# Attention's side work dealt anew over the twelve slots of a sequence, with x and oT in two buffers

### What is the reference?

```
B, T, D = 16, 256, 192; 12 heads of 16
x = layernorm(h)
q, k, v = split(x @ qkv_w.T + qkv_b)
rel_pos = clip(s - t, -16, 16) + 16
attn = softmax((q @ k + q @ rel_pos_emb[rel_pos]) / 4)
h = h + (attn @ v) @ out_w.T + out_b
```

### What was edited?

The values' matmuls go from slot 3 to slot 10 and from WB to UB; the output projection from slot 4 to 6; the second group's relative terms from slot 6 to 4, with the copies of the terms in slots 1, 5 and 9; VectorE copies the probabilities of slots 1, 5, 8 and 9. The transposed x (`xTs`) and the scaled outputs (`oT`) have two buffers each. VectorE's shares of the embedding's normalisation and its other side work are moved to other slots. The waits are changed to match.

```diff
 BIG = 3.0e38
 MASK = -(1 << 12)
 SEED = 1597463007.0
-DVE_SLOTS = (1, 3, 7, 11)
+DVE_SLOTS = (1, 5, 8, 9)
 ACT_SLOTS = tuple(k for k in range(NH) if k not in DVE_SLOTS)
 RING = 6
...
         xn = sb("xn", [P, TC, D])
-        xT = sb("xT", [P, 2, T])
+        xTs = sb("xTs", [P, 2, 2, T])
+        xT = xTs[:, 0, :, :]
 
         ids = sb("ids", [P, NIDS, TILES], I32)
...
             o_sb = sb_b("o_sb", [P, T])
-            oT = sb_b("oT", [P, GRP, T])
+            oT = sb_b("oT", [P, 2, GRP, T])
 
         wout = sb("wout", [P, NATOM, HT, D])
...
-        R_SLOTS = (1, 6, 8)
+        R_SLOTS = (1, 5, 9)
         NORM_EARLY = {0: (0, 1), 1: (2, 3), 2: (4, 5), 3: (6, 7)}
         NORM_LATE = {8: (0, 1), 9: (2, 3), 10: (4, 5), 11: (6, 7)}
         NORM_TAIL, NORM_HEAD = {8: (0, 1), 9: (2,), 10: (3,), 11: (4,)}, {0: (5,), 1: (6,), 3: (7,)}
-        NORM_ODD = {1: (0,), 3: (1,), 4: (2,), 8: (3,), 9: (4,)}
+        NORM_ODD, NORM_EVEN = {3: (0,), 4: (1,), 8: (2,), 11: (3,)}, {0: (4,), 1: (5,), 3: (6,), 4: (7,)}
 
 
...
+                if ahead and k == 10:
+                    u = b + 1
                     act.wait_ge(s["v_psum"], u + 1)
                     act.activation(v1[:, 1 - r, :, :, 0:HD],
-                                   psum[:, WB, 0:TC * D]
+                                   psum[:, UB, 0:TC * D]
                                    .rearrange("p (c h d) -> p c h d", c=TC, d=HD), ACT.Copy)\
                         .then_inc(s["v_ready"], 1)
                 if ahead2 and k == 7:
                     u = b + 2
                     act.wait_ge(s["xT_psum"], u + 1)
-                    act.activation(xT[:, 0, :], psum[:, WB, 0:T], ACT.Copy)
-                    act.activation(xT[0:LAST, 1, :], psum[0:LAST, WB, T:2 * T], ACT.Copy)\
+                    act.activation(xTs[:, r, 0, :], psum[:, WB, 0:T], ACT.Copy)
+                    act.activation(xTs[0:LAST, r, 1, :], psum[0:LAST, WB, T:2 * T], ACT.Copy)\
                         .then_inc(s["xT_ready"], 1)
 
...
                 if before and k == 2:
-                    outputs(b - 1, GRP - 1)
+                    outputs(b - 1, 1 - r, GRP - 1)
                 if now and k in (6, 10):
-                    outputs(b, k // 4 - 1)
+                    outputs(b, r, k // 4 - 1)
                 if now and k in (2, 6, 10):
 
                     g = k // 4
@@ -872,9 +876,9 @@
                     dve.tensor_copy(rinvs[:, :, :, :],
                                     rinv[:, :, :, None].to_broadcast([P, TC, HG, ROW])).then_inc(
                         s["inverse"], 1)
-                if ahead2 and k == 4:
+                if ahead2 and k == 5:
                     xn_rows(b + 2)
-                if before and k == 5:
+                if before and k == 7:
                     u = b - 1
                     dve.wait_ge(s["out_psum"], u + 1)
                     rows = h[:, bass.ds(u * TC, TC), :]
@@ -887,12 +891,12 @@
                 if k % HG == 0:
                     sums(b, k, now, ahead)
 
-            def outputs(b, g):
+            def outputs(b, r, g):
 
                 dve.wait_ge(s["o_ready"], b * GRP + g + 1)
 
-                wait(dve, s["out_psum"], b)
-                dve.tensor_tensor(oT[:, g, :], o_sb[:, :], psum[:, WB, T:2 * T], ALU.mult)\
+                wait(dve, s["out_psum"], b - 1)
+                dve.tensor_tensor(oT[:, r, g, :], o_sb[:, :], psum[:, WB, T:2 * T], ALU.mult)\
                     .then_inc(s["oT_ready"], 1)
 
...
-            def projected(column, w, at):
+            def projected(column, w, at, ru):
 
                 for t in range(2):
                     last = mm(psum[:, UB, column * T:(column + 1) * T],
-                              w[:, t, at * P:(at + 1) * P], xT[:, t, :],
+                              w[:, t, at * P:(at + 1) * P], xTs[:, ru, t, :],
                               start=t == 0, stop=t == 1)
                 return last
...
-                    projected(0, wq, 2)
-                    projected(1, wk, 0).then_inc(s["qk_psum"], 1)
+                    projected(0, wq, 2, 1 - r)
+                    projected(1, wk, 0, 1 - r).then_inc(s["qk_psum"], 1)
                 if ahead and k == 3:
                     u = b + 1
 
                     pe.wait_ge(s["k_ready"], u * 2 + 1)
-                    projected(0, wk, 1)
-                    projected(1, wk, 2).then_inc(s["qk_psum"], 1)
-                    if before:
-                        pe.wait_ge(s["oT_ready"], b * GRP)
-                    for c in range(TC):
-                        for t in range(2):
-                            last = mm(psum[:, WB, c * D:(c + 1) * D], xT[:, t, c * P:(c + 1) * P],
-                                      wv[:, t, :], start=t == 0, stop=t == 1)
-                    last.then_inc(s["v_psum"], 1)
-                if before and k == 4:
-                    u = b - 1
-                    pe.wait_ge(s["oT_ready"], (u + 1) * GRP)
-
-                    pe.wait_ge(s["k_ready"], 2 * (min(b + 2, B) if isinstance(b, int) else b + 2))
-                    if not ahead:
-                        pe.wait_ge(s["r_ready"], B * GRP)
-                        wait(pe, s["h2_ready"], u)
-                    for c in range(TC):
-                        for g in range(GRP):
-                            last = mm(psum[:, UB, c * D:(c + 1) * D],
-                                      oT[:, g, c * P:(c + 1) * P], wo[:, g, :],
-                                      start=g == 0, stop=g == GRP - 1)
-                    last.then_inc(s["out_psum"], 1)
+                    projected(0, wk, 1, 1 - r)
+                    projected(1, wk, 2, 1 - r).then_inc(s["qk_psum"], 1)
+                if ahead and k == 4:
+                    u = b + 1
+
+                    pe.wait_ge(s["k_ready"], u * 2 + 2)
+                    terms(u, 1 - r, 1)
                 if now and k in (5, 9):
 
                     g = k // 4 - 1
-                    if g == 0 and ahead:
-                        pe.wait_ge(s["v_ready"], b + 2)
-                    elif g == 0:
+                    if g == 0:
+                        pe.wait_ge(s["v_ready"], b + 1)
                         wait(pe, s["oT_ready"], b * GRP)
                     elif ahead2:
                         pe.wait_ge(s["xT_ready"], b + 3)
                     else:
                         pe.wait_ge(s["oT_ready"], b * GRP + 1)
                     outputs(b, r, g)
-                if ahead and k == 6:
-                    u = b + 1
-
-                    pe.wait_ge(s["k_ready"], u * 2 + 2)
-                    if before:
-                        pe.wait_ge(s["h2_ready"], b)
-                    terms(u, 1 - r, 1)
+                if before and k == 6:
+                    u = b - 1
+                    pe.wait_ge(s["oT_ready"], (u + 1) * GRP)
+
+                    if ahead:
+                        pe.wait_ge(s["r_ready"], (b + 1) * GRP + 2)
+                    else:
+                        pe.wait_ge(s["v_ready"], B)
+                        wait(pe, s["h2_ready"], u)
+                    for c in range(TC):
+                        for g in range(GRP):
+                            last = mm(psum[:, UB, c * D:(c + 1) * D],
+                                      oT[:, 1 - r, g, c * P:(c + 1) * P], wo[:, g, :],
+                                      start=g == 0, stop=g == GRP - 1)
+                    last.then_inc(s["out_psum"], 1)
                 if ahead2 and k == 7:
                     u = b + 2
                     pe.wait_ge(s["xn_ready"], u + 1)
 
                     if now:
                         pe.wait_ge(s["oT_ready"], b * GRP + 1)
-                    elif ahead:
-                        pe.wait_ge(s["v_ready"], u)
                     for c in range(TC):
                         nc.tensor.transpose(psum[:, WB, c * P:(c + 1) * P], xn[:, c, 0:P],
                                             ident[:, :])
@@ -1218,20 +1211,34 @@
                     u = b + 1
                     pe.wait_ge(s["q_ready"], u * 2 + 2)
 
-                    pe.wait_ge(s["r_ready"], u * GRP + 2)
+                    if before:
+                        pe.wait_ge(s["h2_ready"], b)
+                    else:
+                        pe.wait_ge(s["r_ready"], u * GRP + 2)
                     terms(u, 1 - r, 2)
+                if ahead and k == 10:
+                    u = b + 1
+
+                    pe.wait_ge(s["r_ready"], u * GRP + GRP)
+                    for c in range(TC):
+                        for t in range(2):
+                            last = mm(psum[:, UB, c * D:(c + 1) * D],
+                                      xTs[:, 1 - r, t, c * P:(c + 1) * P], wv[:, t, :],
+                                      start=t == 0, stop=t == 1)
+                    last.then_inc(s["v_psum"], 1)
                 if ahead2 and k == 11:
                     u = b + 2
                     pe.wait_ge(s["xT_ready"], u + 1)
 
-                    wait(pe, s["r_ready"], (u - 1) * GRP + GRP if ahead else 0)
```

(8 more changed lines are left out.)

### What does the profiler show before the change?

One profiled execution on the slowest core, in us unless ns is written; L12 is line 12 of the kernel. 1 busy time (PEld: TensorE's weight loads), 2 busy tenths in 40 slices (PEclk: granted clock), 3 DMA queues, 4 the chain that ended last, 5 costly groups with the idle time before them and its releaser, 6 DMA issues.

```text
span 697.4 us, 15561 instructions
## 1 busy us (share of the span) xinstructions
PE 581.3 (83%) x4578; PEld 467.7 (67%) x4578; DVE 453.7 (65%) x1811; ACT 408.5 (59%) x1288; POOL 214.6 (31%) x148
## 2 busy tenths in 40 slices
PE   1252778899899799999999999999864989999996
PEld 0011556667667577677677677677544789999996
DVE  4566567888988888688788788665746533333322
ACT  1553147586786677867877877877952353333320
POOL 6567766677676777610000000000000000000001
PEclk9995579999999999999999999999996999999998
DMA  1633575555665556532212212212254000000001
GB/s 36 145 44 49 90 160 86 103 93 96 105 102 83 101 88 111 92 64 61 52 45 60 52 46 59 57 43 60 54 226 174 1 23 22 22 22 22 22 23 27
DMA packets 89348, 49.22 MB, mean 71 GB/s; under 512 B 60092, under 2 KB 88396, under 8 KB 89048
## 3 DMA queue, kind: packets, MB, share of 16 engines
q1 hardware_dynamic: 70616, 36.01, 19.3%
q0 software_dynamic: 18688, 12.67, 14.4%
HBM read 32.98 MB, written 15.58 MB: 70 GB/s over the span
## 4 chain that ended last, share of the span: by engine, by line
PE 59%; DVE 17%; ACT 13%; issue 7%; SPq 2%; DMA 1%; ACTq 0%; DVEq 0%
PE psum L1114 12%; PE psum L1272 10%; PE psum L1282 9%; ACT prob L531 5%; PE psum L1180 5%; PE psum L1135 5%; PE psum L1237 4%; PE psum L1105 4%; PE psum L1167 3%; DVE prob L831 3%; DVE shared L712 2%; ACT late L540 2%; PE psum L1242 2%; PE psum L1122 1%; ACT r_sb L556 1%
## 5 line engine op out<-in xcount | busy, mean ns | idle before, releaser
L531 ACT ACTIVATE prob<-prob,smin 128x256 f32<-128x256 f32 x384 | 192.5, 515 | 0.4 <-DVE smin L831 0.4
L831 DVE CUSTOM_DVE_ANT_0 prob<-psum,near 128x256 f32<-128x256 f32 x384 | 142.5, 419 | 43.3 <-PE psum L1105 37.1
L1135 PE MATMUL psum<-ident,prob 128*128 128x128 f32 x768 | 118.4, 277 | 22.4 <-ACT late L540 17.2
L1135 PEld LDWEIGHTS psum<-ident,prob 128*128 128x128 f32 x768 | 89.9, 142 | 41.4 <-ACT prob L531 12.4
L540 ACT ACTIVATE late<-psum 128x512 f32<-128x512 f32 x128 | 76.4, 597 | 19.3 <-PE psum L1135 19.3
L487 POOL DMA_DIRECT2D by_row<-shared x2 | 1.1, 574 | 262.8 <-DVEq L1011 262.8
L531 ACT ACTIVATION_READ_ACCUMULATOR prob<-prob,smin 128x1 f32 x384 | 80.0, 208 | 0.0
L664 ACT ACTIVATE late<-psum 128x512 f32<-128x512 f32 x48 | 28.7, 597 | 77.1 <-PE psum L1272 77.1
L1282 PE MATMUL psum<-shared,late 128*128 128x192 f32 x384 | 65.3, 327 | 0.0
L1114 PE MATMUL psum<-xT,wk 128*128 128x256 f32 x192 | 52.5, 413 | 12.0 <-ACT kT L564 12.0
L1282 PEld LDWEIGHTS psum<-shared,late 128*128 128x128 f32 x384 | 62.0, 190 | 0.7 <-issue 0.7
(11 more groups left out here) (161 smaller groups left out, 1026.5 us busy)
## 6 DMA issues: line engine op xcount, KB each, us to landing
rel_terms<-r_sb SPq DMA_DIRECT2D x48, 252.0 KB, 2.1
near<-rel_terms SPq DMA_DIRECT2D x384, 24.0 KB
near<-in_win SPq DMA_DIRECT2D x1, 3840.0 KB, 12.7
wout<-in_wout SPq DMA_DIRECT2D x1, 2880.0 KB, 10.0
out_y<-h SPq DMA_DIRECT2D x16, 96.0 KB
out_y<-h SPq DMA_DIRECT2D x16, 91.5 KB
shared<-in_w SPq DMA_DIRECT2D x1, 768.0 KB, 6.0
shared<-in_w SPq DMA_DIRECT2D x1, 576.0 KB, 7.8
```

What stands on the lines that cost most here:

```text
L531: ins = act.activation(prob[:, m, c, :], prob[:, m, c, :], ACT.Exp, bias=smin[:, m, c:c + 1], scale=-1.0, accum_out=rsum[:, g, c, hg:hg + 1])
L831: last = dve.tensor_tensor_reduce(prob[:, m, c, :], psum[:, S0 + hg, c * T:(c + 1) * T], rel[:, g, c, hg, REL_AT[c]:REL_AT[c] + T], 1.0, B ...
L1135: last = nc.tensor.transpose(psum[:, T0 + k % 2, t * T + c * P:t * T + (c + 1) * P], prob[:, k % RING, c, t * P:(t + 1) * P], ident[:, :])
```

### How long did it take before?

| what | value |
|---|---|
| time, median of 3 runs | 697.51 us (697.41 to 702.6) |
| the profiled execution | 699.24 us, its span 697.4 us |
| TensorE (PE) busy | 581.3 us, 83% of the span |
| VectorE (DVE) busy | 453.7 us, 65% |
| ScalarE (ACT) busy | 408.5 us, 59% |
| GpSimd (POOL) busy | 214.6 us, 31% |
| the chain that ended last | PE 59%, DVE 17%, ACT 13%, issue 7% |

### What did the forecast say?

TensorE was taken to bound most of each attention body, busy 24.38 of 26.00 us. Returning 1.5 us less 0.5 us for bank waits gives 1.0 us over some 15 bodies, 15 us: 683 us, between 671 and 697.

### Faster or slower?

The edit cost 0.58% of the run time.

The changed kernel takes 701.67 us (median of 20 runs, 697.11 to 705.34), the kernel before 697.03 us (median of 20 runs): a ratio of 1.0058, 95% interval 1.0039 to 1.0076. It is 0.6% slower.

What follows compares the result with a forecast made beforehand.

Steps and rivals of the forecast that it cites:

- ScalarE's copies of the probabilities, 0.85 us a body: Attention loop, slots 6 to 10: TensorE's wait for these copies, 0.85 us a body, goes if TensorE bounds those slots.
- the waiting and some draining: Attention slots 6 to 10: 0.85 us of copy waits plus some pipeline draining return, 1.5 us a body in all.
- the new waits on the one bank: Shared PSUM bank: output projection (slot 6), values (10) and queries (11) wait behind copies, costing 0.5 us a body.
- The way to the slower side: Rival: the bank's chained waits cost 0.6 us at three places, 1.8 us a body; about 705 us; chance 0.10.
- 683 us: Whole kernel: forecast time, from 1.0 us saved per body over some 15 bodies, 15 us.
- the keys' wait: Attention loop: TensorE's wait for the keys' copy stays, 1.0 us in two bodies.
- ScalarE has less to do in slots 8 and 9: Attention slots 8 and 9: copies go to VectorE, relieving ScalarE where it led; no separate size given.
- The reading of the chain: Chain of waits leaves TensorE for 7.2 us along ScalarE's exponentials and copies, slots 6 to 10; work moves there.

### Why was the prediction wrong?

The main cause: the changed kernel is 0.6% slower because TensorE's output projection and its values each wait, in every body, for ScalarE to copy the relative terms out of the PSUM bank that they share, and ScalarE makes that copy only after the copy of the attention's output, which TensorE finishes late in the slot before. One body of the attention took 26.56 us after the change and 25.91 us before. With ScalarE's two copies in the other order in slots 5 and 9, and nothing else different, the changed kernel took 682.08 us instead of 701.67 us, and a body 25.08 us. With the order turned in slot 9 alone it took 692.12 us and a body 25.82 us: 0.74 us for each wait.

- That TensorE was held in the kernel before by ScalarE's copies of the probabilities, 0.85 us a body, and that the change would take this wait away: right. It is gone after the change. It stays gone with VectorE's copies of the probabilities put back at their old slots, so it does not hang on these; that TensorE's moved products cover it, rather than VectorE's side work standing elsewhere, is not shown separately.
- That the waiting and some draining would return 1.5 us a body: too much. Without the two new waits a body is 0.83 us shorter than before, with the queries' wait for the values' copy (0.24 us in one body of two) still in it: about 1.0 us, an estimate from these rows.
- That the new waits on the one bank would cost 0.5 us a body in all, at three places: this step failed, and it turned the sign. Two of the three cost 1.48 us. The way to the slower side had put 0.6 us on each place, 1.8 us in all, which was much nearer. It came to 705 us; with 1.5 us returned, its 1.8 us make 0.3 us a body, 702 us over 15 bodies, and 701.67 us were measured.
- Why it was sized too small: the order on ScalarE was not followed. In slot 5 the program copies the attention's output first, then the terms. The output comes from products that TensorE runs in the same slot, so the terms' copy cannot start before TensorE has ended them, and then TensorE has only four transposes, 0.44 us, until it needs the bank. The two copies take from 331.59 to 332.43 us. A row of the kernel before had a price to start from: there TensorE waited 0.28 us in slot 2 for a copy of terms.
- That 683 us came out after all, 682.08 us, with the two copies turned is in part luck: that is not the kernel that was forecast, and its body gains 0.83 us, not 1.0 us.
- That the keys' wait stays, 1.0 us in two bodies: right, it is 1.0 us after.
- That ScalarE has less to do in slots 8 and 9, as VectorE makes these copies, was taken as part of the gain. By itself it gives none: in the kernel before, the copies' new places alone made it 703.11 us. They took the wait for ScalarE away, but in every other body of the loop VectorE's copy of slot 9 then stood behind 1.40 us of normalisation and TensorE waited 1.75 us for it. In the new dealing, with the two waits gone, they give 0.30 us a body and 8.6 us of the kernel's time.
- The loss shows less in the total, 4.6 us, than in the body, 0.65 us times some 15 bodies. Where the loop begins, two waits on VectorE fell from 1.65 and 2.16 us to 0.69 and 1.11 us, and in the last two bodies the waits for copies of the probabilities fell from 5.7 to 2.5 us.

The reading of the chain was also taken too far. The 7.2 us in which the chain lay on ScalarE before were not 7.2 us of slack: TensorE worked through most of them and idled 0.84 us. What a wait returns starts from its own rows, not from the chain's share.

### What carries over to other kernels?

When work moves into a buffer that others use, follow for each new neighbour the whole loop of release: which engine frees it, what stands ahead of that on the same engine, and whether this in turn waits for the engine that is to be fed. Two copies in the wrong order, in two slots, cost here 1.48 us of a 26.56 us body. A gain from dealing work anew can be sized well and still be lost to one such loop, so look first at the idle time of the copying engine just before the copy (0.92 us on ScalarE in slot 5 here): if it idles while something ready waits behind, turn the order.

### What did the runs show of the hardware?

A wait of TensorE cost half as much again as its idle row. The row showed 0.48 us; without the wait the body was 0.74 us shorter. Both runs of products beside the gap took longer with it: the four transposes ahead ran out with nothing behind them (0.60 us to their end, where the next product otherwise starts after 0.44 us), and the output projection needed 2.05 us from its start to the next transposes instead of 1.95 us. The Trainium skill, "Perfetto Trace Analysis", section "Tensor Engine Instruction (MATMUL, LD_WEIGHTS)", says that the end of a TensorE instruction in the profile is estimated and not observed. The trace agrees in so far as ends overlap the next starts by 0.16 us here (transposes of 0.60 us start 0.44 us before the next product). A difference from start to start of the same instructions in two traces is the safer measure.
